# Turning the next input in two rotating banks during the last z projection, with the part groups around it reordered

## The edit

The next input is turned in two banks of the rotation, both chunks ahead of the last z projection; the decay sums of both chunks come from one matmul as 32 rows; cumulate stands ahead of the intra products. ScalarE makes the last z copy and both high parts ahead of its last decay exponential. VectorE takes statistics before the fifth convolution, normalises before chunk 1's mask, copies the sums and makes both low parts before the last mask, and finishes y of chunk 0 behind the first state addition of chunk 1. SyncE's order is as before.

```diff
-        acs_row = sb("acs_row", [HEADS, 2, TOK])
+        acs_row = sb("acs_row", [CH * HEADS, 2, P])
...
-        X_ORDER = ([("x", i) for i in range(PAIRS)] + [("dt", 0)] + [("z", i) for i in range(CH * G2)]
-                   + [("cum", 0)] + [("xT", i) for i in range(PAIRS)])
+        X_ORDER = ([("x", i) for i in range(PAIRS)] + [("dt", 0)] + [("z", i) for i in range(CH * G2 - 1)]
+                   + [("xn", c) for c in range(CH)] + [("z", CH * G2 - 1), ("cum", 0)] + [("xT", i) for i in range(PAIRS)])
...
                 def transpose_xn(u, c):
                     if not u.exists():
                         return
                     wait(pe, xn_ready, u, c + 1)
-
-                    if c == 0:
-                        wait(pe, dt_v, u.back(1), 1)
-                    else:
-                        wait(pe, lo_ready, u, c)
+                    x_free(u.back(1), ("xn", c))
+                    bank = x_bank(u.back(1), ("xn", c))
                     for k in range(KD):
-                        ins = pe.transpose(ps_t[:, k * P:(k + 1) * P], xn[:, c, k * P:(k + 1) * P],
+                        ins = pe.transpose(bank[:, k * P:(k + 1) * P], xn[:, c, k * P:(k + 1) * P],
                                            ident[:, :])
...
-                    for c in range(CH):
-                        ins = pe.matmul(bank[0:HEADS, (c + 1) * P:(c + 2) * P], a[:, u.b, c, :], tri[:, :],
-                                        start=True, stop=True)
-                    ins.then_inc(cum_ps.sem, 1)
+                    pe.matmul(bank[0:CH * HEADS, P:2 * P], a_u, tri[:, :], start=True, stop=True
+                              ).then_inc(cum_ps.sem, 1)
...
                     off_diagonal(u, 1, 0)
                     off_diagonal(u, 1, 1)
+                    for c in range(CH):
+                        transpose_xn(n.ahead(1), c)
                     next_z(3)
+                    if more:
+                        cumulate(n)
                     intra(u, 1, 0)
                     intra(u, 1, 1)
-                    if more:
-                        cumulate(n)
-                    transpose_xn(n.ahead(1), 0)
                     new_state(u, 1, 0)
                     new_state(u, 1, 1)
                     next_turned(0)
                     next_turned(1)
+                    next_turned(2)
                     intra(u, 1, 2)
-                    transpose_xn(n.ahead(1), 1)
                     intra(u, 1, 3)
-                    next_turned(2)
                     next_turned(3)
                     next_turned(4)
                     c_dot_b(n, 0)
...
                     decay_exp(u, 1, 2)
+                    if more:
+                        z_copy(n, 3)
+                        for c in range(CH):
+                            xn_high(n.ahead(1), c)
                     decay_exp(u, 1, 3)
                     if more:
-                        z_copy(n, 3)
-                        xn_high(n.ahead(1), 0)
                         exp_cum(n)
                         x_tok_copy(n, 0)
                         x_tok_copy(n, 1)
-                        xn_high(n.ahead(1), 1)
                         x_tok_copy(n, 2)
...
                     if more:
                         dt_bias(n)
+                        statistics(n.ahead(1))
                     next_conv(4)
                     if more:
                         keep_history(n)
                     add_state(u, 0, 1)
                     add_intra(u, 0, 1)
+                    if more:
+                        normalise(n.ahead(1))
                     mask_cb(u, 1)
                     scale_inputs(u, 1)
                     if more:
                         dt_first(n)
-                    if more:
-                        statistics(n.ahead(1))
                     mask(u, 1, 0)
                     if more:
                         dt_second(n)
                     from_state(u, 1, 0)
                     from_state(u, 1, 1)
                     if more:
-                        normalise(n.ahead(1))
+                        cum_copy(n)
+                        for c in range(CH):
+                            xn_low(n.ahead(1), c)
                     mask(u, 1, 1)
-                    finish(u, 0)
                     add_intra(u, 1, 0)
-                    if more:
-                        cum_copy(n)
-                        xn_low(n.ahead(1), 0)
                     decay_state(u, 1)
                     add_state(u, 1, 0)
-                    if more:
-                        xn_low(n.ahead(1), 1)
+                    finish(u, 0)
                     add_intra(u, 1, 1)
                     add_state(u, 1, 1)
                     finish(u, 1)
```

More of the change, by code:

```diff
@@ L284, in phase1 @@
         zg_v = zg.rearrange("b (i c p) d -> b i p c d", c=CH, p=P)
-        X_ORDER = ([("x", i) for i in range(PAIRS)] + [("dt", 0)] + [("z", i) for i in range(CH * G2)]
-                   + [("cum", 0)] + [("xT", i) for i in range(PAIRS)])
+        X_ORDER = ([("x", i) for i in range(PAIRS)] + [("dt", 0)] + [("z", i) for i in range(CH * G2 - 1)]
+                   + [("xn", c) for c in range(CH)] + [("z", CH * G2 - 1), ("cum", 0)] + [("xT", i) for i in range(PAIRS)])
         NX = len(X_ORDER)
-        X_FREED = {"dt": dt_vT, "x": tap_ready, "cum": cum_ready, "z": z_copied, "xT": x_tok_ready}
+        X_FREED = {"dt": dt_vT, "x": tap_ready, "cum": cum_ready, "xn": lo_ready, "z": z_copied, "xT": x_tok_ready}
         def x_bank(u, use):
@@ L316, in spread_rows @@
                         wait(sp, bc_loaded[c], u.back(2), 16)
-                    sp.dma_start(acs_d[u.b].rearrange("c h i -> h c i"),
-                                 acs_row[:, u.b, :].rearrange("h (c i) -> h c i", c=CH)
+                    sp.dma_start(acs_d[u.b].rearrange("c h i -> (c h) i"), acs_row[:, u.b, :]
                                  ).then_inc(row_stored.sem, 16)
@@ L396, in x_free @@
                     kind, i = X_ORDER[j % NX]
-                    wait(pe, X_FREED[kind], w, i + 1)
+                    if kind != "xn":
+                        wait(pe, X_FREED[kind], w, i + 1)
+                    elif w.ahead(1).exists():
+                        wait(pe, lo_ready, w.ahead(1), i + 1)
+                    else:
+                        kind, i = X_ORDER[(j - 4) % NX]
+                        wait(pe, X_FREED[kind], w, i + 1)
                 def transpose_xn(u, c):
@@ L621, in _ @@
                 for i in range(CH * G2):
+                    if i == CH * G2 - 1:
+                        for c in range(CH):
+                            transpose_xn(u0.ahead(1), c)
                     project_z(u0, i)
@@ L624, in _ @@
                         transpose_dt(u0)
-                for c in range(CH):
-                    transpose_xn(u0.ahead(1), c)
                 cumulate(u0)
@@ L641, in xn_high @@
                     act.activation(xnT_hi[:, :, c * P:(c + 1) * P],
-                                   ps_t[:, :].rearrange("p (k t) -> p k t", k=KD),
+                                   x_bank(u.back(1), ("xn", c))[:, :].rearrange("p (k t) -> p k t", k=KD),
                                    ACT.Copy).then_inc(hi_ready.sem, 1)
@@ L848, in cum_copy @@
                     tot = bank[:, 32:32 + CH * HEADS].rearrange("p (c h) -> p c h", c=CH)
-                    accT = bank[0:HEADS, P:P + TOK]
+                    accT = bank[0:CH * HEADS, P:2 * P]
                     wait(dve, cum_ps, u, 1)
@@ L1037, in _ @@
                 statistics(u0.ahead(1))
+                normalise(u0.ahead(1))
                 for i in range(PAIRS):
@@ L1043, in _ @@
                 dt_second(u0)
-                normalise(u0.ahead(1))
                 for c in range(CH):
```

## The program it belongs to

```python
def _L0_attn_ref(u, ...):            # x + attn(layernorm(x)), then x + ffn(layernorm(x))
    zxbcdt = u @ in_proj_w.T         # z, x|B|C, dt
    xBC = silu(conv_b + sum(conv_w[:, k] * xp[:, k:k + L, :] for k in range(4)))
    dt = softplus(dt_raw + dt_bias)
    a = dt * A                       # per chunk of 128 tokens, per head
    A_cs = jnp.cumsum(a, axis=2)
    Lmat = jnp.exp(A_cs[:, :, :, None, :] - A_cs[:, :, None, :, :])   # masked causal
    scores = (C @ B.T)[..., None] * Lmat * dt
    y = scores @ x + C @ state * exp(A_cs)       # intra and off-diagonal part
    state = state * exp(A_cs[-1]) + (dt * decay_end * B) @ x
    y = (y + x * D) * silu(z)
    return rmsnorm(y) * norm_w @ out_proj_w.T
```

## The kernel as it stood

| what | value |
|---|---|
| time, median of 3 | 3087.12 us (3086.8 to 3089.24) |
| profiled execution, own time | 3085.11 us |
| its span | 3083.3 us |
| mean granted TensorE clock | 0.983 |
| busy PE / DVE / ACT / POOL | 96% / 72% / 56% / 8% |

### One profiled run, no edit

One profiled execution on the slowest core, in us unless ns is written; L12 is line 12 of the kernel. 1 busy time (PEld: TensorE's weight loads), 2 busy tenths in 40 slices (PEclk: granted clock), 3 DMA queues, 4 the chain that ended last, 5 costly groups with the idle time before them and its releaser, 6 DMA issues. The chain is left out here.

```text
span 3083.3 us, 57153 instructions
## 1 busy us (share of the span) xinstructions
PE 2956.6 (96%) x20956; PEld 2506.2 (81%) x20956; DVE 2222.9 (72%) x4141; ACT 1722.4 (56%) x3518; POOL 236.4 (8%) x260
## 2 busy tenths in 40 slices
PE   8999999999999999999669999999999999999999
PEld 7777777778777877877358898888988988988988
DVE  6899889899988988988675555555555555555554
ACT  5787787778778777787632332432433433423423
POOL 0111101111110111111000000000000000000000
PEclk8999999999999999999779999999999999999999
DMA  3223313322321331232421121221221221221210
GB/s 126 86 101 123 115 70 123 123 80 105 123 114 71 123 123 70 115 123 86 177 96 56 68 82 46 76 82 44 78 82 44 78 80 46 78 72 51 82 54 15
DMA packets 82280, 268.71 MB, mean 87 GB/s; under 512 B 10624, under 2 KB 12032, under 8 KB 73488
## 3 DMA queue, kind: packets, MB, share of 16 engines
q1 hardware_dynamic: 82208, 267.85, 23.3%
HBM read 183.42 MB, written 84.41 MB: 87 GB/s over the span
## 5 line engine op out<-in xcount | busy, mean ns | idle before, releaser
L1444 PE MATMUL q<-x2T_hi,fc 128*128 128x256 f32 x2048 | 518.6, 287 | 0.6 <-ACT r L1518 0.6
L1445 PE MATMUL q<-x2T_lo,fc 128*128 128x256 f32 x2048 | 507.2, 281 | 0.0
L1456 PE MATMUL q<-proj,r_hi 128*128 128x512 f32 x1024 | 407.3, 398 | 0.0
L1456 PE MATMUL q<-proj,r_lo 128*128 128x512 f32 x1024 | 404.9, 395 | 0.0
L869 DVE SCALAR_TENSOR_TENSOR acc<-raw,cw,acc 128x256 f32<-128x256 f32 x960 | 392.3, 473 | 4.6 <-ACT acc L669 3.7
L115 PE MATMUL ps_x<-xnT_hi,w_hi 128*128 128x256 f32 x1280 | 387.2, 302 | 1.5 <-DVE xnT_lo L813 1.5
L1444 PEld LDWEIGHTS q<-x2T_hi,fc 128*128 128x128 f32 x2048 | 387.5, 189 | 0.9 <-ACT r L1518 0.8
L1445 PEld LDWEIGHTS q<-x2T_lo,fc 128*128 128x128 f32 x2048 | 387.9, 189 | 0.0
L707 ACT ACTIVATE e_buf<-e_buf,cum 128x128 f32<-128x128 f32 x1024 | 325.4, 393 | 71.7 <-DMA e_buf<-acs_dram 71.7
L115 PE MATMUL ps_x<-xnT_lo,w_hi 128*128 128x256 f32 x1280 | 359.9, 281 | 0.0
L115 PE MATMUL ps_x<-xnT_hi,w_lo 128*128 128x256 f32 x1280 | 359.8, 281 | 0.0
(11 more groups left out here) (188 smaller groups left out, 6416.4 us busy)
## 6 DMA issues: line engine op xcount, KB each, us to landing
e_buf<-acs_dram SPq DMA_DIRECT2D x64, 1024.0 KB, 5.8
gate_in_dram<-zs SPq DMA_DIRECT2D x32, 1024.0 KB, 8.1
gated_dram<-y SPq DMA_DIRECT2D x64, 512.0 KB, 3.0
y_in<-gated_dram SPq DMA_DIRECT2D x32, 1024.0 KB, 6.0
z_in<-gate_in_dram SPq DMA_DIRECT2D x32, 1024.0 KB, 7.8
x_in<-x_dram SPq DMA_DIRECT2D x32, 512.0 KB, 6.1
x<-x_dram SPq DMA_DIRECT2D x32, 512.0 KB, 3.6
out_dram<-o_buf SPq DMA_DIRECT2D x64, 256.0 KB, 2.0
```

The source lines that it names most:

```text
L1444: pe.matmul(dst, w, xnT_hi[:, k, :], start=(k == 0), stop=False)
L1445: pe.matmul(dst, w, xnT_lo[:, k, :], start=False, stop=False)
L1456: ins = pe.matmul(ps_d[c][:, :], t[:, f, c * P:(c + 1) * P], proj[:, f, :], start=(f == 0 and t is r_hi), stop=(f == MF - 1 and t is r_lo))
```

## A guess before measuring

The prediction took a loop through decay exponentials, mask, row store and broadcast to set the pace together with TensorE. Its terms, 1.3 + 1.8 + 1.9 = 5.0 us a unit, counted as 4.8, gave 148 us over 31 steps: 3235 us, range 3130 to 3285.

## On the chip

The edit cost 5.0% of the run time.

| what | before | after |
|---|---|---|
| time, median | 3086.98 us (3086.8 to 3089.24) | 3243.85 us (3238.87 to 3244.5) |
| ratio, 95% interval | | 1.0503 (1.0485 to 1.0521) |
| span of the profiled execution | 3083.3 us | 3241.5 us |
| mean granted TensorE clock | 0.983 | 0.961 |
| period of a unit, from the row stores | 45.09 us | 50.27 us |

The kernel became slower by 156.9 us, or 5.06 us for each of 31 steps. The periods come from the first and last row store between 240 and 1200 us: before, 283.5 and 1185.2 with 20 periods between; after, 256.9 and 1161.8 with 18. Phase 2 only moved: its first transpose of y starts at 1561.1 us before and 1719.0 after, and the last of them 1453.7 and 1454.0 us later.

The account below looks back on a forecast made before the run.

Parts of the forecast that it names:

- A loop over decay exponentials, mask, row store and broadcast: ScalarE's first decay exponential waits 2.2 us a unit for broadcast rows, so this path sets the pace together with TensorE.
- The rival: Broadcast has more slack than its wait shows; TensorE alone paces, gaining 1.7 us, ending near 3035 us; faster given 0.12.
- The statistics ahead of the fifth convolution: Statistics, 1.28 us before their aggregation, precede the convolution that ScalarE's last SiLU awaits: 1.3 us a unit more.
- The z copy and the two high parts ahead of the last decay exponential: On ScalarE, about 0.59 us each, now standing before that exponential: 1.8 us a unit more.
- The row store issues 1.9 us later behind the last mask: On SyncE, behind y's first half, finished later: 4.2 us after the mask instead of 2.34.
- What is given back: TensorE's waits, 1.0 us for the intra sum and 0.65 for the turning bank, and one small matmul: at most 1.8 us.

## Review

### Why the prediction was right, and where a step of it was off

The prediction said 3235 us (3130 to 3285) and slower; measured were 3243.85 us.

The main cause, of about three quarters of the loss: the row of decay sums waits in SyncE's queue behind the store of y of chunk 0, whose finish the change moved behind the state's addition. The row is copied at 701.2 us and stored only at 709.8; ScalarE's wait for the broadcast rose from 2.2 to 8.0 us a unit. With the row store issued first and nothing else altered, the changed kernel took 3125.26 us: 118.6 of the lost 156.9 us came back. With only the finish moved in the kernel before, it took 3202.0 us, 109.7 us more than the kernel before beside it (3092.35). With only the two stores swapped in the kernel before, it took 3085.75 us, 6.6 us less: the order of the stores alone is not what costs.

Point by point:

- *A loop over decay exponentials, mask, row store and broadcast sets the pace beside TensorE, though ScalarE's wait for the broadcast was only 2.2 us a unit.* Right. With the finish alone moved, the row store came 3.4 us later behind the last mask (5.73 us instead of 2.34) and the kernel lost 3.5 us a step, so no slack absorbed any of it. The rival, a broadcast with slack and a gain for TensorE, was to end near 3035 us and is refuted by that run.
- *The statistics ahead of the fifth convolution put 1.3 us on the loop.* The stretch up to the last SiLU grew by 1.47 us. The aggregation, which I had left out, is the rest: from the start of the statistics to the start of the fifth convolution it is 1.47 us (736.00 to 737.47).
- *The z copy and the two high parts ahead of the last decay exponential put 1.8 us on it.* The stretch grew by 1.45 us. Three single durations of 0.58 to 0.59 were summed, but back to back they follow every 0.48 us: 701.34 to 702.29 for two high parts, 0.95 us. By the Trainium skill, page "TensorE: Matmul & The Clock Gate", section "Architectural detail: the array is 16× 32×32, not 1× 128×128", ScalarE's queue is strictly first in, first out; the trace agrees, as the last decay exponential starts at 702.29, right behind them.
- *The row store issues 1.9 us later behind the last mask.* It was 2.16 us. I had put 0.35 us between y's store and the row store; it was 0.63 and 0.73 in the two units.
- *Left out:* the way from the row store to the next exponential grew by 0.64 us. The row store landed after a median of 2.2 us instead of 1.7, now 0.63 us behind the issue of y's store of 512 KB instead of 1.09; with the row store first it took 1.4 us. By the Trainium skill, page "DMA: Bandwidth & Descriptors", section "Issuing engines are not separate DMA queues", all of these transfers interleave on the same 16 DMA engines; the three landing times agree.
- *What is given back, at most 1.8 us a unit.* The wait for the turning bank did go (13.6 us over 21 units before), the one for the intra sum did not (1.3 us a unit against 1.0), and none of it can show while the loop is longer. The unit before took 45.1 us, not the 45.7 that I had from a count of waits in the window.

The terms came to 5.0 us, of which I counted 4.8; the time shows 5.06 a step. So close a number is partly luck: one term was 0.35 us too large, two were 0.2 and 0.3 too small, and one of 0.64 was left out. These cancel only in part; in the one pair of units the four stretches grew by 5.72 us, and only the average growth of a unit, 5.19, comes near the sum.

What stays open is the rest with the row store first: 3125.26 us against 3092.35 for the kernel before beside it, 33 us. VectorE's waits make 5.0 us a unit there against 3.7 before. Those for ScalarE are 3.65 in both; new are 0.8 us for GpSimd's product and 0.5 for the decay sums. TensorE's waits rose from 1.6 to 2.6 us a unit. I took the wait for GpSimd for a cost of the late finish, but with the finish put back as well, the kernel took 3146.79 us, 21.5 us more. In that trace GpSimd's product runs beside the state's decay (2.54 us instead of 1.22) and TensorE waits longer for the intra sum (2.89 us instead of 1.75). Which of the two weighs more wasn't separated, nor were the new places of the statistics and of the high parts tried alone with the row store first.

### What to carry to other kernels

Before an operation is moved to free one engine, look for what its end releases in an in-order queue of another: here a store of y, which nobody was waiting for, stood ahead of a small store that the next step's first work needed. A short wait can still lie on the loop that sets the pace: follow it once round, from one step to the same point of the next, and price every move by what it adds to that round. When such a move loses, try the order of the queue before the move is undone: the late finish cost 79 us with the row store behind it and gained 21.5 us with the row store first.

### What the runs showed of the hardware

- VectorE's product of two SBUF tensors takes 1.22 us alone and 2.54 or 2.95 us when GpSimd's product (1.90 us, SBUF tensors too) starts before it. In both cases it ends 1.08 us behind GpSimd's end (716.97 behind 715.89 for the state's decay with the row store first and the finish put back, 715.46 behind 714.38 for the scaled inputs in the changed kernel), and where GpSimd's product ended 0.23 us after the decay's start, in the kernel before, the decay took 1.30 us, which fits a wait for that end and not a slower run. Sums that read one PSUM tensor took 0.68 us beside the same GpSimd product. The Trainium skill, page "SBUF — State Buffer", section "Who interferes with whom", says that a VectorE instruction with two SBUF inputs contends with a GpSimd one that reads SBUF; both kinds of rows agree. It also means that removing a wait for GpSimd can bring it back as a longer instruction, as it did here (0.82 us of wait against 1.32 us of length).
- TensorE's granted clock was 1.00 over the intra products after a wait of 0.70 us in the changed kernel and 0.50 (1.2 of 2.4 GHz) after a wait of 2.89 us with the row store first and the finish put back, where 32 of them took 1.97 us instead of 1.15.
